# First graph layer: the node's own term on GpSimd ahead of the adjacency product, and two VectorE steps swapped

**Profiler page.** One profiled execution on the slowest core, in us unless ns is written; L12 is line 12 of the kernel. 1 busy time (PEld: TensorE's weight loads), 2 busy tenths in 40 slices (PEclk: granted clock), 3 DMA queues, 4 the chain that ended last, 5 costly groups with the idle time before them and its releaser, 6 DMA issues.

```text
span 466.4 us, 7783 instructions
## 1 busy us (share of the span) xinstructions
PE 417.9 (90%) x2608; PEld 350.7 (75%) x2608; DVE 346.5 (74%) x842; ACT 257.8 (55%) x526; POOL 147.9 (32%) x141
## 2 busy tenths in 40 slices
PE   1736699999998999999998999999998999999991
PEld 1734698679886998689877897689877997689580
DVE  1267955599857986699858986699848986699744
ACT  3227463376717575477717574567727574665523
POOL 1361002431443242332443242432443142531222
PEclk9965889999999999999999999999999999999996
DMA  7950047010842048100832057100922063000101
GB/s 243 333 212 23 2 132 252 23 46 2 295 134 70 2 158 271 46 25 2 315 110 67 0 188 239 45 22 15 310 103 67 0 200 115 0 0 1 45 0 45
DMA packets 37123, 48.49 MB, mean 104 GB/s; under 512 B 1520, under 2 KB 18416, under 8 KB 36976
## 3 DMA queue, kind: packets, MB, share of 16 engines
q1 hardware_dynamic: 37104, 48.25, 31.0%
HBM read 44.05 MB, written 4.19 MB: 103 GB/s over the span
## 4 chain that ended last, share of the span: by engine, by line
PE 81%; DVE 6%; issue 4%; DMA 3%; ACT 3%; POOL 1%; SPq 0%; DVEq 0%; POOLq 0%; ACTq 0%
PE ps L303 16%; PE ps L304 15%; PE ps L305 15%; PE ps L320 12%; PE ps L406 10%; PE ps L347 3%; PE ps L311 3%; DMA adjT<-in_adjT 2%; PE ps L327 2%; PE ps L399 2%; PE ps L442 1%; PE ps L357 1%; DMA adjN<-in_adjN 1%; DVE w2l L1014 1%; POOL rstd L1072 1%
## 5 line engine op out<-in xcount | busy, mean ns | idle before, releaser
L303 PE MATMUL ps<-sig_h,w2h 128*128 128x256 f32 x320 | 94.9, 297 | 1.5 <-DVE w2l L1014 1.5
L304 PE MATMUL ps<-sig_l,w2h 128*128 128x256 f32 x320 | 91.6, 286 | 0.0
L305 PE MATMUL ps<-sig_h,w2l 128*128 128x256 f32 x320 | 91.4, 286 | 0.0
L507 ACT ACTIVATE xN<-xN,shift,rstd 128x128 f32<-128x128 f32 x64 | 26.4, 484 | 83.4 <-DVE shift L723 83.4
L1072 POOL TENSOR_TENSOR rstd<-rstd,neg_half 128x4 f32<-128x4 f32 x32 | 47.4, 1482 | 71.6 <-DVE rstd L718 71.6
L320 PEld LDWEIGHTS ps<-yd,adjT 128*128 128x128 f32 x512 | 61.0, 199 | 8.0 <-issue 3.9
L320 PE MATMUL ps<-yd,adjT 128*128 128x128 f32 x512 | 61.4, 283 | 4.2 <-DMA adjT<-in_adjT 2.5
L303 PEld LDWEIGHTS ps<-sig_h,w2h 128*128 128x128 f32 x320 | 61.5, 192 | 4.1 <-issue 4.1
L304 PEld LDWEIGHTS ps<-sig_l,w2h 128*128 128x128 f32 x320 | 61.3, 192 | 0.0
L305 PEld LDWEIGHTS ps<-sig_h,w2l 128*128 128x128 f32 x320 | 61.3, 192 | 0.0
L406 PE MATMUL ps<-em,msg 128*128 128x512 f32 x128 | 57.4, 592 | 0.0
(11 more groups left out here) (129 smaller groups left out, 939.6 us busy)
## 6 DMA issues: line engine op xcount, KB each, us to landing
adjN<-in_adjN SPq DMA_DIRECT2D x16, 1024.0 KB, 5.6
adjT<-in_adjT SPq DMA_DIRECT2D x16, 1024.0 KB, 7.3
xT<-in_xT SPq DMA_DIRECT2D x16, 256.0 KB, 5.6
xN<-in_xN SPq DMA_DIRECT2D x16, 256.0 KB, 2.8
out<-mixed SPq DMA_DIRECT2D x16, 256.0 KB, 2.4
em<-in_w2T SPq DMA_DIRECT2D x1, 1088.0 KB, 11.2
gate_tiles<-in_staged SPq DMA_DIRECT2D x1, 640.0 KB, 10.8
first_weights<-in_first_weights SPq DMA_DIRECT2D x1, 128.0 KB, 2.1
```

The costliest lines, as they stand in the source:

```text
L303: nc.tensor.matmul(o, wh, parts[0], start=start, stop=False)
L304: nc.tensor.matmul(o, wh, parts[1], start=False, stop=False)
L305: return nc.tensor.matmul(o, wl, parts[0], start=False, stop=stop)
L507: i = nc.scalar.activation(out_[:, b, :], src[:, b, :], ACT.Identity, bias=sh[:, b:b + 1], scale=rs[:, b:b + 1])
```

**Timings so far.**

| what | value |
|---|---|
| median of 3 (lowest, highest) | 469.66 us (468.26, 470.08) |
| profiled execution: its time, its span | 468.37 us, 466.4 us |
| busy: TensorE, VectorE, ScalarE, GpSimd | 90%, 74%, 55%, 32% |
| the chain that ended last: TensorE, VectorE, issue, DMA | 81%, 6%, 4%, 3% |
| TensorE busy from 124 to 176 us, granted clock | 50.62 us, 1.00 |
| TensorE idle before split products, by "issue" | 9.6 us in 14 waits, the longest 1.1 us |
| granted clock from 30 to 40 us | 0.50 |

**Computes.**

```python
# first layer, x: (16, 512, 128), adj: (16, 512, 512)
adj_hat = adj + eye(N)
d = sum(adj_hat, -1) ** -0.5
out = einsum('bnf,of->bno', (d[:, :, None] * adj_hat * d[:, None, :]) @ X, W) + b
x = layernorm(x + relu(out))
# second layer
h = relu(bn1(conv1d(x^T, conv1_w)));  h = bn2(conv1d(h, conv2_w, 17 taps))
x_conv = relu(h + x^T)^T
s = x @ w_se.T + b_se;  A = exp(-|s_n - s_m|^2) * mask
x_nmp = A @ relu(x @ w_msg.T + b_msg)
x = layernorm(x + gru([x_conv, x_nmp], x))
```

**Patch.** GpSimd forms `own = dinv*yd + b0` in two passes as soon as `yd` is there, in the columns 0 to 127 of each of the four rows of the tile `far`, whose other use lies later. VectorE then makes `z = dinv*product + own`, four passes with a scalar for each node block, in the same place. `z1`, `z2` and `z3` are gone. In the loop's GpSimd list both graphs' `own` stand ahead of both powers. On VectorE the low half of slot 0 and the shift of slot 1 change places.

```diff
         xT = two("xT", [P, N])
         deg = two("deg", [P, NB])
         dinv = two("dinv", [P, NB])
-        yd = z1 = z2 = z3 = two("yd", [P, NB, D])
+        yd = two("yd", [P, NB, D])
         xN = y0 = x1N = two("xN", [P, NB, D])
         stats, stats1 = two("stats", [P, NB, 6]), two("stats1", [P, NB, 6])
         mv, mv1 = two("mv", [P, NB, 2]), two("mv1", [P, NB, 2])
...
 
         near = two("near", [P, 2, PW - 1])
         far = two("far", [P, PHASES, PW])
+        own = z = [tile[:, :, 0:D] for tile in far]
         mixed = two("mixed", [P, PHASES, PW - 1])
         outN = [tile[:, :, 0:D] for tile in mixed]
         sig_h, sig_l = (
...
 
             def first_layer_out(pair, s):
                 dve.wait_ge(l0_mm, after(pair, s))
-                nc.vector.tensor_tensor(z1[s][:], blocks(bank(ADJ_BANK[s])), yd[s][:], ALU.add).then_inc(z1_ok, 1)
+                dve.wait_ge(own_ok, after(pair, s))
+                for b in range(NB):
+                    i = nc.vector.scalar_tensor_tensor(z[s][:, b, :], bank(ADJ_BANK[s])[:, b * D:(b + 1) * D], dinv[s][:, b:b + 1],
+                                                       own[s][:, b, :], ALU.mult, ALU.add).then_inc(z_ok, 1)
 
             def first_layer_sum(pair, s):
 
-                dve.wait_ge(z3_ok, after(pair, s))
+                dve.wait_ge(z_ok, NB * after(pair, s))
                 dve.wait_ge(xN_in[s], loaded(pair))
-                nc.vector.scalar_tensor_tensor(y0[s][:].rearrange("p b d -> p (b d)"), z3[s][:].rearrange("p b d -> p (b d)"), 0.0,
-                                               xN[s][:].rearrange("p b d -> p (b d)"), ALU.max, ALU.add).then_inc(y0_ok, 1)
+                nc.vector.scalar_tensor_tensor(y0[s][:], z[s], 0.0, xN[s][:], ALU.max, ALU.add).then_inc(y0_ok, 1)
 
             def first_layer_norm(pair, s):
                 dve.wait_ge(y0_ok, after(pair, s))
...
                     first_layer_norm(pair + 1, 1)
                 gate_r_out(pair, 0)
                 if not last:
+                    x1_lo(pair + 1, 1 - par, 0)
                     first_shift(pair + 1, 1)
-                    x1_lo(pair + 1, 1 - par, 0)
                 state_factor(pair, 0)
                 new_state_in(pair, 0)
                 if not last:
...
             def degrees(pair, s):
                 rsqrt(dinv[s][:], deg[s][:], (deg_ok, after(pair, s)), dinv_ok)
 
-            def first_layer_scale(pair, s):
-
-                pool.wait_ge(z1_ok, after(pair, s))
-                nc.gpsimd.tensor_tensor(z2[s][:], z1[s][:], dinv[s][:].unsqueeze(2).to_broadcast([P, NB, D]), ALU.mult).then_inc(z2_ok, 1)
-
-            def first_layer_bias(pair, s):
-                pool.wait_ge(z2_ok, after(pair, s))
-                nc.gpsimd.tensor_tensor(z3[s][:], z2[s][:], b0_rep[:].unsqueeze(1).to_broadcast([P, NB, D]), ALU.add).then_inc(z3_ok, 1)
+            def first_layer_own(pair, s, first):
+
+                pool.wait_ge(yd_ok, after(pair, s))
+                if not first:
+                    pool.wait_ge(farl_ok, after(pair - 1, s))
+                    pool.wait_ge(mixedl_ok, after(pair - 1, s))
+                nc.gpsimd.tensor_tensor(own[s], yd[s][:], dinv[s][:].unsqueeze(2).to_broadcast([P, NB, D]), ALU.mult).then_inc(scaled_ok, 1)
+                pool.wait_ge(scaled_ok, after(pair, s))
+                nc.gpsimd.tensor_tensor(own[s], own[s], b0_rep[:].unsqueeze(1).to_broadcast([P, NB, D]), ALU.add).then_inc(own_ok, 1)
 
             def first_rsqrt(pair, s):
                 rsqrt(rstd[s][:], rstd[s][:], (var_ok, after(pair, s)), rstd_ok)
...
                     second_rsqrt(pair - 1, 1)
                 if not last:
                     degrees(pair + 1, 1)
-                    first_layer_scale(pair + 1, 0)
-                    first_layer_bias(pair + 1, 0)
+                    first_layer_own(pair + 1, 0, False)
+                    first_layer_own(pair + 1, 1, False)
                     first_rsqrt(pair + 1, 0)
-                    first_layer_scale(pair + 1, 1)
-                    first_layer_bias(pair + 1, 1)
                     first_rsqrt(pair + 1, 1)
                 state_kept(pair, 0, par)
                 if not last:
...
             degrees(0, 0)
             degrees(0, 1)
             pool.wait_ge(b0_in, 16)
-            first_layer_scale(0, 0)
-            first_layer_bias(0, 0)
+            first_layer_own(0, 0, True)
             rsqrt(bn_tmp[:, 0:2], bn_tmp[:, 0:2], (fold_var, 1), fold_pow)
             first_rsqrt(0, 0)
-            first_layer_scale(0, 1)
-            first_layer_bias(0, 1)
+            first_layer_own(0, 1, True)
             first_rsqrt(0, 1)
             near_tap_sums()
             near_signals(0, 0, True)
```

More of the change, by code:

```diff
@@ L185, in gnn_kernel @@
         out_stored = [sem(f"out_stored{s}") for s in range(2)]
-        deg_ok, dinv_ok, y_mm, yd_ok, l0_mm, z1_ok, z2_ok, z3_ok, y0_ok = (sem(x) for x in (
-            "deg_ok dinv_ok y_mm yd_ok l0_mm z1_ok z2_ok z3_ok y0_ok").split())
+        deg_ok, dinv_ok, y_mm, yd_ok, l0_mm, scaled_ok, own_ok, z_ok, y0_ok = (sem(x) for x in (
+            "deg_ok dinv_ok y_mm yd_ok l0_mm scaled_ok own_ok z_ok y0_ok").split())
         mv_ok, var_ok, rstd_ok, shift_ok, x1N_ok = (sem(x) for x in "mv_ok var_ok rstd_ok shift_ok x1N_ok".split())
```

**After the run.** Run time went down by 0.86%.

The changed kernel took 465.39 us (465.22 to 465.52, four runs) against 469.17 us, a ratio of 0.9914 (95% interval 0.9893 to 0.9936). Its profiled execution took 465.33 us, with a span of 463.5 us. VectorE is busier, 359.2 us instead of 346.5, and the kernel is faster all the same.

What follows compares the result with a forecast made beforehand. The prediction took TensorE to bound the kernel. From 469.66 us it subtracted 3.2 us for the loop and 1.5 us for the first pair, giving 465.0 us, range 462.3 to 467.6.

Steps and rivals of the forecast that it cites:

- Both graphs' powers about 2 us earlier: Loop: without the 2.60 us VectorE wait for GpSimd, less 0.3 us longer product pass, both graphs' rstd comes about 2 us earlier.
- TensorE bounds the loop, and only its waits can be won: Loop: TensorE works 50.62 of 52 us, idling mostly 1.14 us before the next pair's first 1x1 convolution.
- The swap puts the second shift behind the low half, so the normalisation gains only 0.4 us: Loop: second shift at about 144.9 instead of 145.28 us, so the normalisation before the transposes ends only about 0.4 us earlier.
- The forecast of 0.45 us a body: Loop: TensorE reaches the transposes 1.1 us earlier but must wait for the normalisation, so each body gains 0.45 us.
- The first pair 1.5 us faster, "GpSimd will be done by then": First pair: two tiny VectorE operations (0.98, 1.24 us) no longer run beside GpSimd's passes; the chain comes about 1.5 us forward.
- the loop's term: Seven loop bodies that prepare a pair: 0.45 us a body, 3.2 us gained in all.
- The feared slowing by GpSimd's passes: GpSimd's passes slow VectorE's mixed-phase and low-half passes by 1 us a pair; TensorE waits, about 474 us; chance of slower 0.05.

**Why the prediction came out at the right time, and with two wrong terms.**

**The main cause.** GpSimd's two passes left the path between the adjacency product and the statistics. That lets GpSimd's power, VectorE's shift and ScalarE's normalisation of the second graph come earlier, and TensorE waits less in front of the next pair's 1x1 convolutions: a loop body takes 51.37 us instead of 51.98, 4.3 us over seven bodies; the whole kernel became 3.8 us shorter. With the two VectorE steps back in their old order and GpSimd's new work kept, a body takes 50.81 us and the kernel 462.16 us; with the swap alone a body takes 51.83 us and the kernel 467.16 us. So the moved work makes the gain, 1.17 us a body by itself, and the swap on top of it costs 0.56.

**Both graphs' powers about 2 us earlier: right for the second graph, and by another route.** The prediction reckoned 2.60 us of waiting for GpSimd less 0.3 us for the longer product pass (0.42 measured, 1.11 against 0.69). Counted back from one fixed point of TensorE's list, the first product of the third gate, the first graph's power came only 1.04 us earlier, mainly because the two low-half passes ahead of it on VectorE became 1.5 us longer together beside GpSimd's moved work (2.06 us to 3.56). The second graph's came 1.89 us earlier: its sum had not waited for its own GpSimd passes but, through ScalarE, for the first graph's shift. That shift started 1.05 us earlier and took 0.16 us instead of 1.00, since no GpSimd pass runs beside it any more. The prediction had this relief in the first pair and not in the loop.

**TensorE bounds the loop, and only its waits can be won: right.** Its waits under split products fell from 9.6 us in all to 5.0, and the difference of 4.6 us is, to 0.3 us, what the seven bodies became shorter by.

**The swap puts the second shift behind the low half, so the normalisation gains only 0.4 us: right in kind, small in size.** Counted from the same fixed point, the normalisation began 0.49 us earlier (145.48 - 142.66 against 146.32 - 143.99). The forecast of 0.45 us a body left out that the next ScalarE pass had itself waited for the late convolution; the swap alone, which moves no normalisation, won 0.15 us by that. Together this comes to 0.64, near the 0.61 measured. The place of the wait that is left was forecast wrong: it is in front of the second 1x1 convolution (0.7 us), not in front of the transposes, which are ready when TensorE comes to them.

**What the prediction did not draw from its own argument** is that the swap had become harmful. With the power 1.9 us earlier the shift no longer waits: its input was ready at 144.67 us, before the low half's source at 145.50. In these two kernels the swap won 0.15 us a body where the shift waits longer than the low half does, and lost 0.56 where it does not.

**The first pair 1.5 us faster, "GpSimd will be done by then": wrong, and this step failed.** The two tiny VectorE operations did fall from 0.98 and 1.24 us to 0.17 each. But the first pair's lists are ordered otherwise than the loop's: GpSimd reached the own term of the first graph only at 18.86 us, behind both degree powers, and VectorE stood in front of the product's passes until 21.28 us with the scaling of the second graph behind it. The second graph's own term stood behind two powers and ended at 28.66 us, when the product that it was to precede was just done (23.15 + 5.44 = 28.59). The first pair gained nothing. By the medians it lost 0.5 us (4.3 in the loop, 3.8 in all), a difference that is good to about 1 us: with the swap alone, whose first pair is that of the kernel before, the same reckoning leaves 1.0 us over. In the profiled executions the first distance product, with which the first pair's chain hands over to TensorE, came at 60.22 us instead of 58.39. With the second graph's scaling and own term moved ahead and nothing else changed, that product came at 56.79 us, 1.6 us ahead of the kernel before, and the kernel took 463.20 us with a loop body of 51.40 us, as before that move. So a gain of about the forecast 1.5 us belongs to an order that the change does not have.

**The sum.** Forecast 3.2 + 1.5 = 4.7 us, measured 3.8, of which the loop makes 4.3 and the first pair, as what is left, -0.5. That 465.0 us was met so closely (465.39) is luck: the loop's term came out 1.1 us larger than forecast, and the first pair's 2.0 us smaller.

**The feared slowing by GpSimd's passes: there, but off the path.** The prediction's way to a slower kernel was that GpSimd's moved passes slow VectorE's. In the loop the low-half pass of the convolution's output went from 1066 to 1718 ns, and VectorE took up the product 1.0 us later against TensorE's work than before (133.63 - 143.99 against 131.31 - 142.66, counted from the third gate's first product). The power of the second graph still came 0.8 us ahead of the low half's source, so by these rows TensorE saw nothing of it. No run took this slowing away by itself.

**What to carry to other kernels.**

When a step is taken off the path, look again at every ordering choice that was made for the wait it removes: a swap that helps while the shift waits for its input hurts once the input is early. Read the order of each engine's list in the first iteration by itself, since work that is "early enough" in the loop can stand behind unrelated steps there. Follow a wait to the next place where it can come back before counting it as won. And look for what waits for a wait: here the second graph gained through the first graph's shift, by way of ScalarE.

**What was not expected of the hardware.**

The first pair differs between executions even where its program is the same. The swap alone leaves the first pair as it is in the kernel before, yet the second adjacency product, which started at 21.59 us there and at 21.64 before, took longer, in the timeline of the swap alone:

```profile
21.59 5.46 PE L320 MATMUL ps<-yd,adjT 128*128 128x128 f32 x32 [3.26 <-DMA adjT<-in_adjT]
```

against 3.84 us in the kernel before. The granted clock from 20 to 30 us was 0.79 and 0.88, and the first distance product came 1.6 us later, at 59.96 us. TensorE had been waiting in either case, 3.26 and 2.47 us. In these two kernels VectorE waits for that product, so its length counts in full. In the changed kernel it took 5.44 us and counted little, because the own term ended later still. So single traces of the first pair can be compared only with the product's length beside them.

The slowing of VectorE beside GpSimd moved rather than vanished. The mean over all 32 shifts, 410 ns before, is 193 ns after, and the low-half pass grew as told above; the page of the profile after has

```profile
L878 DVE SCALAR_TENSOR_TENSOR xcl<-gc,xch 128x512 fp32r<-128x512 f32 x16 | 26.9, 1718 | 5.3 <-ACT xch L605 5.3
```

Both are VectorE passes with two inputs in SBUF, and they are slow where a GpSimd pass runs beside them. The Trainium skill, page "SBUF — State Buffer", section "Who interferes with whom", says that a VectorE instruction with two SBUF inputs contends with a GpSimd instruction that reads SBUF; this case's traces agree, with 0.16 us for a shift alone and 1.24 beside the bias pass.
